# Layer norm's scaling on ScalarE and the weight sums on VectorE, in a fused attention and feed forward kernel

### What is the reference?

```python
# x: (16, 4096, 1024) f32; 16 heads of 64; windows of 256 rows at a step of 128
qkv = x @ W_qkv + b_qkv
# in each window the scores are 64 x 64 (features by features)
attn = softmax(einsum('bhndw,bhnew->bhnde', qw, kw) * 64 ** -0.5)
o = einsum('bhnde,bhnew->bhndw', attn, vw)      # 16 windows x 256 rows = 4096 rows
x = layernorm(x + o @ W_out + b_out)            # no gain, no bias, eps 1e-5
# weights are int32 in -127..127, times 1/127; hidden size 3072
h = silu(x @ (w_gate / 127).T) * (x @ (w_up / 127).T)
x = layernorm(x + h @ (w_down / 127).T)
```

### Which lines change?

Layer norm's scaling moves from VectorE to ScalarE: as scale and bias of an activation, once into the bfloat16 copy (attention stage only) and once in place. For that VectorE makes minus the mean and GpSimd multiplies it with the root. The small layer norm buffers become four deep, and the residual input xr three deep in the attention stage. The five sums of a weight block move from GpSimd to VectorE, three in one step and two in the next, between the copies of q and of k; their stores stay in GpSimd's queue. GpSimd's own instructions after the roots are two bias adds together. Some buffers are laid out anew, the first loads of the feed forward are issued a little apart from each other, and ScalarE waits for the last stores of both bfloat16 buffers before the feed forward, as the silu buffers now lie there.

```diff
 # GpSimd
             def root(r):
+                k = r % 4
                 g.wait_ge(s_mv, r + 1)
-                if r >= 2:
-                    g.wait_ge(s_norm, r - 1)
-                g.tensor_scalar(veps[:, r % 2, :], mv[:, r % 2, 1:2], EPS, None, ALU.add).then_inc(s_veps, 1)
+                g.tensor_scalar(veps[:, k, :], mv[:, k, 1:2], EPS, None, ALU.add).then_inc(s_veps, 1)
...
+                g.tensor_tensor(nmr[:, k, :], nmean[:, k, :], rstd[:, k, :], ALU.mult).then_inc(s_nmr, 1)
...
                 if i >= 2:
                     for r in (2 * (i - 2), 2 * (i - 2) + 1):
                         root(r)
-                        if r + 2 < NRT:
-                            add_bias(r + 2)
+                    for r in (2 * (i - 2) + 2, 2 * (i - 2) + 3):
+                        if r < NRT:
+                            add_bias(r)
                 p = (i - 3) // 2
                 if 0 <= p < NP:
                     if i % 2 == 1:
                         if p + 1 < NP:
                             raw_load(p + 1)
-                        for k in range(3):
-                            weight_sum(p, k)
                     else:
-                        for k in range(3, 5):
-                            weight_sum(p, k)
                         sums_store(p)
 # SyncE
-            xr_load(0)
-            xr_load(1)
+            for r in range(XR):
+                xr_load(r)
             for r in range(NRT):
-                if r + 2 < NRT:
-                    xr_load(r + 2)
+                if 1 <= r and r + XR - 1 < NRT:
+                    xr_load(r + XR - 1)
                 q.wait_ge(s_norm, r + 1)
                 q.dma_start(y1_h.ap()[128 * r:128 * (r + 1), :], y1[:, r % 3, :]).then_inc(s_y1st[r % 3], 16)
 # VectorE
+            def weight_sum(p, k):
+                w11, w12, w21, w22 = (raw[:, p % 2, e, :, d, :] for e in range(2) for d in range(2))
+                one, two, op = ((w11, w12, ALU.add), (w11, w22, ALU.add), (w21, w22, ALU.add),
+                                (w21, w11, ALU.subtract), (w12, w22, ALU.subtract))[k]
+                if k == 0:
+                    v.wait_ge(s_raw[p % 2], 16 * (p // 2 + 1))
+                    if p:
+                        v.wait_ge(s_wst, 64 * p)
...
                 if j is not None:
                     qk_evac(j, 0)
-                if i >= 3:
-                    normalize(2 * (i - 3) + 1)
+                p = (i - 3) // 2
+                if 0 <= p < NP:
+                    for k in range(3) if i % 2 == 1 else range(3, 5):
+                        weight_sum(p, k)
                 if j is not None:
                     qk_evac(j, 1)
 # ScalarE
+            def normalize(r):
+
+                a.wait_ge(s_nmr, r + 1)
+                if r < NRT:
+                    if r >= 2:
+                        a.wait_ge(s_y1bst[r % 2], 16 * (r // 2))
+                    a.activation(y1b[:, r % 2, :], y1[:, r % 3, :], AF.Identity, bias=nmr[:, r % 4, :],
+                                 scale=rstd[:, r % 4, :]).then_inc(s_y1b, 1)
+                    a.wait_ge(s_y1b, r + 1)
+                a.activation(y1[:, r % 3, :], y1[:, r % 3, :], AF.Identity, bias=nmr[:, r % 4, :],
+                             scale=rstd[:, r % 4, :]).then_inc(s_norm, 1)
...
                 if i >= 3:
-                    cast(2 * (i - 3) + 1)
+                    normalize(2 * (i - 3))
                 if 1 <= i <= NGW:
                     o_evac(i - 1, 0)
...
                 if 1 <= i <= NGW:
                     o_evac(i - 1, 1)
-                if i >= 2:
-                    cast(2 * (i - 2))
-            cast(NRT - 1)
+                if i >= 3:
+                    normalize(2 * (i - 3) + 1)
+            normalize(NRT - 2)
+            normalize(NRT - 1)
```

More of the change, by code:

```diff
@@ L45 @@
 _off = BASE
-for _name, _size in [("free", 28 * KB), ("wqkv", 48 * KB), ("x", 16 * KB), ("v", 24 * KB),
+for _name, _size in [("free", 26 * KB), ("wqkv", 48 * KB), ("x", 16 * KB), ("v", 24 * KB),
                      ("wout", 16 * KB), ("qk", 20 * KB), ("bqk", 8 * KB), ("attn", 8 * KB),
-                     ("soft", 8 * KB), ("bo", 4 * KB), ("xr", 8 * KB), ("y1", 12 * KB),
-                     ("y1b", 4 * KB), ("sg", 2 * KB), ("small", 768)]:
+                     ("soft", 8 * KB), ("bo", 4 * KB), ("xr", 12 * KB), ("y1", 12 * KB),
+                     ("y1b", 4 * KB), ("small", 768)]:
     AT[_name] = _off
     _off += _size
+XR = 3
 WD_AT = AT["x"] + 8 * KB
@@ L137, in build_program @@
     s_wo, s_ident, s_bias, s_bo = sem("wout_in"), sem("ident_in"), sem("bias_in"), sem("bo_in")
-    s_x, s_xr, s_yr = many("x_in", 2), many("xr_in", 2), many("y1r_in", 2)
+    s_x, s_xr, s_yr = many("x_in", 2), many("xr_in", XR), many("y1r_in", 2)
     s_raw, s_wst, s_wd = many("raw_in", 2), sem("w_sums_out"), many("wd_in", 8)
@@ L152, in build_program @@
                                              sem("arecip_done"), sem("a_done"))
-    s_resid, s_bn, s_mv, s_norm = sem("resid"), sem("bn_stats"), sem("mean_var"), sem("normed")
+    s_resid, s_bn, s_mv, s_nmean = sem("resid"), sem("bn_stats"), sem("mean_var"), sem("minus_mean")
     s_c1, s_csub, s_cadd, s_c22, s_c11 = (sem("M1_t"), sem("minus_C21"), sem("plus_C12"), sem("C22"),
@@ L158, in build_program @@
     s_vev, s_exp, s_oev, s_y1b = sem("v_evac"), sem("exp_done"), sem("O_evac"), sem("y1b_cast")
+    s_norm = sem("normed")
     s_a, s_b = sem("M4_copy"), sem("M5_copy")
@@ L162, in build_program @@
     s_const, s_xrb, s_veps, s_rstd = sem("consts"), sem("xr_bias"), sem("var_eps"), sem("rstd_done")
+    s_nmr = sem("minus_mean_rstd")
     s_wsum, s_ysum, s_t = sem("w_sum"), sem("y_sum"), sem("M4_minus_M5")
@@ L178, in build_program @@
     bo = at("bo", [128, D], F32, AT["bo"])
-    xr = at("xr", [128, 2, D], F32, AT["xr"])
+    xr = at("xr", [128, XR, D], F32, AT["xr"])
     y1 = at("y1", [128, 3, D], F32, AT["y1"])
@@ L188, in build_program @@
     bst = at("bst", [128, 2, 2, 6], F32, so + 384)
[L189 to L192, removed]
+    mv = at("mv", [128, 4, 2], F32, so + 480)
+    veps = at("veps", [128, 4, 1], F32, so + 512)
+    rstd = at("rstd", [128, 4, 1], F32, so + 544)
+    nmean = at("nmean", [128, 4, 1], F32, so + 576)
+    nmr = at("nmr", [128, 4, 1], F32, so + 608)
+    nhalf = at("nhalf", [128, 1], F32, so + 640)
     raw = at("raw", [128, 2, 2, 2, 2, 512], BF16, AT["free"])
@@ L197, in build_program @@
     yraw = at("yraw", [128, 2, 8, 512], BF16, AT["free"])
[L198 to L203, removed]
+    yd = at("y_sums_a", [128, 2, 4, 512], BF16, AT["free"] + 16 * KB)
+    yd2 = at("y_sums_b", [128, 3, 4, 512], BF16, AT["free"] + 24 * KB)
+    wa = at("wa", [128, 2, 4, 2, 512], BF16, AT["free"] + 36 * KB)
+    wb = at("wb", [128, 2, 3, 2, 512], BF16, AT["free"] + 52 * KB)
+    ca = at("ca", [128, 2, D], F32, AT["free"] + 64 * KB)
+    cb = at("cb", [128, D], F32, AT["xr"] + 8 * KB)
     cc = at("cc", [128, 2, D], F32, AT["x"])
@@ L206, in build_program @@
     h = at("h", [128, 24, D], BF16, H_AT)
[L207 to L210, removed]
+    sg21, sg12, sg11, sg22 = (at(f"sg{n}", [128, 512], BF16, AT["y1b"] + k * KB)
+                              for k, n in enumerate((21, 12, 11, 22)))
     unit = [es.enter_context(nc.psum_tensor(f"unit{i}", [128, D], F32)) for i in range(4)]
@@ L217, in build_program @@
     down_ps = [bank_x, bank_y, bank_z, bank_v]
-    y_of = {1: yd[:, 1], 2: yraw[:, 0, 0:4], 3: yd[:, 2], 4: yd[:, 0], 5: yraw[:, 1, 4:8], 6: yd2[:, 0],
-            7: yd2[:, 1]}
+    y_of = {1: yd[:, 1], 2: yraw[:, 0, 0:4], 3: yd2[:, 0], 4: yd[:, 0], 5: yraw[:, 1, 4:8], 6: yd2[:, 1],
+            7: yd2[:, 2]}
     y11, y12, y21, y22 = yraw[:, 0, 0:4], yraw[:, 1, 0:4], yraw[:, 0, 4:8], yraw[:, 1, 4:8]
@@ L239, in raw_load @@
                 g.dma_start(raw[:, p % 2], wgu_h.ap()[p]).then_inc(s_raw[p % 2], 16)
[L241 to L249, removed]
             def sums_store(p):
@@ L260, in y_sum @@
                 dst, one, two, op = ((yd[:, 0], y21, y11, ALU.subtract), (yd[:, 1], y11, y22, ALU.add),
-                                     (yd[:, 2], y12, y22, ALU.subtract), (yd2[:, 0], y11, y12, ALU.add),
-                                     (yd2[:, 1], y21, y22, ALU.add))[k]
+                                     (yd2[:, 0], y12, y22, ALU.subtract), (yd2[:, 1], y11, y12, ALU.add),
+                                     (yd2[:, 2], y21, y22, ALU.add))[k]
                 g.tensor_tensor(dst, one, two, op).then_inc(s_ysum, 1)
@@ L269, in add_bias @@
             def add_bias(r):
-                g.wait_ge(s_xr[r % 2], 16 * (r // 2 + 1))
-                g.tensor_tensor(xr[:, r % 2, :], xr[:, r % 2, :], bo[:, :], ALU.add).then_inc(s_xrb, 1)
+                g.wait_ge(s_xr[r % XR], 16 * (r // XR + 1))
+                g.tensor_tensor(xr[:, r % XR, :], xr[:, r % XR, :], bo[:, :], ALU.add).then_inc(s_xrb, 1)
             def root(r):
+                k = r % 4
                 g.wait_ge(s_mv, r + 1)
-                if r >= 2:
```

(69 more changed lines are left out.)

### What does the profiler show before the change?

One profiled execution on the slowest core, in us unless ns is written; L12 is line 12 of the kernel. 1 busy time (PEld: TensorE's weight loads), 2 busy tenths in 40 slices (PEclk: granted clock), 3 DMA queues, 4 the chain that ended last, 5 costly groups with the idle time before them and its releaser, 6 DMA issues.

```text
span 2620.9 us, 39885 instructions; the slowest of 8 cores (2602.5 to 2620.9 us)
## 1 busy us (share of the span) xinstructions
PE 2496.9 (95%) x14336; PEld 1158.5 (44%) x14336; DVE 1628.0 (62%) x1764; ACT 608.5 (23%) x810; POOL 827.9 (32%) x611
## 2 busy tenths in 40 slices
PE   6998889899959999999999999999999999999998
PEld 2444444444424444444444444444444444444443
DVE  1476657667646666766665675667566566756653
ACT  0222222222213301320330132033013203302320
POOL 2146566656452223113222211321221142122210
PEclk9999999999979999999999999999999999999999
DMA  9376676675659553452445445244444524443422
GB/s 177 69 205 187 205 195 198 200 210 173 182 177 245 173 145 129 157 170 100 157 151 136 136 150 172 97 156 157 137 137 153 161 105 160 147 144 132 152 79 89
DMA packets 154912, 406.32 MB, mean 155 GB/s; under 512 B 76000, under 2 KB 77024, under 8 KB 139104
## 3 DMA queue, kind: packets, MB, share of 16 engines
q10 hardware_dynamic: 27648, 176.17, 20.4%
q1 hardware_dynamic: 112704, 169.40, 20.2%
q0 software_dynamic: 14368, 58.20, 11.0%
HBM read 317.23 MB, written 105.91 MB: 161 GB/s over the span
## 4 chain that ended last, share of the span: by engine, by line
PE 76%; DMA 7%; POOL 6%; DVE 4%; issue 4%; ACT 1%; SPq 1%; DVEq 0%; POOLq 0%; ACTq 0%
PE unit L558 44%; PE unit L632 25%; DMA xr<-x 6%; POOL wsum L249 3%; PE unit L517 2%; PE unit L447 2%; DVE y L730 1%; PE unit L460 1%; DMA wqkv_bf<-wqkv 1%; POOL xr L271 1%; PE unit L435 1%; ACT y1b L825 1%; DVE bst L721 1%; DVE y L716 1%; POOL rstd L279 0%
## 5 line engine op out<-in xcount | busy, mean ns | idle before, releaser
L632 PE MATMUL unit<-wd_bf,h 128*128 128x512 bf16 x3072 | 664.3, 379 | 0.0
L335 POOL TENSOR_TENSOR ca<-ca,cb 128x1024 f32<-128x1024 f32 x96 | 227.4, 2369 | 855.7 <-ACT cb L881 855.7
L632 PEld LDWEIGHTS unit<-wd_bf,h 128*128 128x128 bf16 x3072 | 300.6, 98 | 362.5
L558 PE MATMUL unit<-yraw,wa 128*128 128x512 bf16 x1536 | 366.1, 382 | 14.3 <-ACT ca L875 8.3
L730 DVE TENSOR_SCALAR y<-y,mv,rstd 128x1024 f32<-128x1024 f32 x128 | 266.3, 2080 | 165.9 <-POOL rstd L279 165.6
L558 PE MATMUL unit<-y_sums_a,wa 128*128 128x512 bf16 x1536 | 362.8, 379 | 1.0 <-DVE y L716 1.0
L558 PE MATMUL unit<-y_sums_b,wb 128*128 128x512 bf16 x1536 | 347.2, 379 | 0.0
L716 DVE TENSOR_TENSOR y<-unit,xr 128x1024 f32<-128x1024 f32 x128 | 156.4, 1222 | 271.8 <-PE unit L632 217.1
L765 DVE TENSOR_TENSOR cc<-unit,ca 128x1024 f32<-128x1024 f32 x96 | 117.5, 1224 | 265.0 <-POOL ca L335 265.0
L517 PE MATMUL unit<-wout_bf,attn_out 128*128 128x512 bf16 x1024 | 240.7, 396 | 9.1 <-DVE k_tm L667 9.1
L558 PEld LDWEIGHTS unit<-yraw,wa 128*128 128x128 bf16 x1536 | 150.8, 98 | 197.9 <-issue 18.6
(11 more groups left out here) (60 smaller groups left out, 2300.2 us busy)
## 6 DMA issues: line engine op xcount, KB each, us to landing
wa<-wa_scr ACTq DMA_DIRECT2D x96, 1024.0 KB, 5.2
wb<-wb_scr ACTq DMA_DIRECT2D x96, 768.0 KB, 4.7
xr<-x SPq DMA_DIRECT2D x64, 512.0 KB, 4.7
y_scr<-y SPq DMA_DIRECT2D x64, 512.0 KB, 3.8
xr<-y_scr SPq DMA_DIRECT2D x64, 512.0 KB, 3.2
out<-y SPq DMA_DIRECT2D x64, 512.0 KB, 2.7
y1b_scr<-y1b SPq DMA_DIRECT2D x64, 256.0 KB, 3.4
raw<-wgu POOLq DMA_DIRECT2D x12, 1024.0 KB, 8.9
```

Of the source, the lines that this page charges most:

```text
L335: g.tensor_tensor(ca[:, i % 2, :], ca[:, i % 2, :], cb[:, :], ALU.subtract).then_inc(s_t, 1)
L558: mm = t.matmul(bank[:, 512 * gu:512 * (gu + 1)], w[:, 128 * dc:128 * (dc + 1)], y_of[m][:, dc, :], start=begin and dc == 0, stop=dc == 3, ...
L632: mm = t.matmul(down_ps[rt % 4][:, 512 * k:512 * (k + 1)], h[:, hc, 128 * rt:128 * (rt + 1)], wd[:, hc, 512 * k:512 * (k + 1)], start=(hc ...
```

### What were the times without the change?

| what | before |
|---|---|
| median of three runs | 2619.56 us |
| the profiled execution, its time | 2622.43 us |
| its span on the slowest core | 2620.9 us |
| spans of all cores | 2602.5 to 2620.9 us |
| busy share TensorE / VectorE / ScalarE / GpSimd | 95% / 62% / 23% / 32% |
| TensorE busy in 300 to 400 us (attention) | 83.71 us of 100 |
| TensorE busy in 700 to 800 us (attention to feed forward) | 61.91 us of 100 |
| TensorE busy in 800 to 1030 us (feed forward) | 230.00 us of 230 |
| granted TensorE clock in the same three stretches | 0.89, 0.80, 1.00 of full speed |

### What happened to the run time?

New time over old: 1.0619, so slower.

The changed kernel took 2782.2 us (median of four runs: 2780.72, 2781.8, 2782.59 and 3222.35 us), the kernel before 2621.59 us beside it (2618.03, 2619.56, 2623.62 and 2701.61 us). The ratio is 1.0619 (medians of the rest, 2781.8 to 2619.56 us), 95% interval 1.0602 to 1.0637. The profiled execution's span is 2780.7 us on the slowest core, 159.8 us more than before.

The account below looks back on a forecast made before the run. TensorE has no gap from the feed forward's second group on, so only attention, the step to the feed forward and the tail could change. Terms +176, -46, about -15 and +1 make +115 us: 2730 us, range 2685 to 2780.

Parts of the forecast that it names:

- The main cause: Attention, VectorE's first sum of a block: waits until all stores of the block before land, delaying k's copy and the projection; +176 us.
- The other side: Attention: stores land before VectorE asks, no stall forms, the whole 60 us are won, 2560 us; faster by over 0.2%: 8%.
- Eleven stalls of 16 us: Attention, every second step: bank free at 28.5 us after a projection's end, TensorE there at 12.3; 11 stalls, +176 us.
- That the second bias add, with its load of x, is what the stores wait for: GpSimd's queue in attention: x landed at 12.5 us, bias added at 15, four stores issued at 17.5, last landed at 25.
- Less 46 us of excess: Attention, the 22 steps with stalls: today's excess, put down to weight sums in GpSimd's queue, goes; 46 us off the sum.
- Less about 15 us at the step to the feed forward: Between attention and feed forward: the change wins about 15 us there.
- The tail: End of the kernel: the change costs 1 us there.

### Why the prediction named the cause and still missed the time

It forecast 2730 us with a range up to 2780, and 89% for slower, from a sum of +115 us. The kernel took 2782.2 us, and the spans differ by 159.8 us: direction and mechanism were right, and the sum was 45 us short. The steps that failed are three of its terms. The first weight block's wait for its own load and the slow clock behind every stall (a wait of TensorE for the copy of k) stood at nothing and measured 19.1 and 20.2 us; the 15 us to be won at the step to the feed forward came to 1.0. Against them, 57.7 us of an old loss went, where the sum had 46.

**The main cause: VectorE waits for stores that GpSimd issues too late. Right.** The sums are single buffered, so the first sum of a block must wait until the stores of the block before have landed. On GpSimd that wait came a whole step later. On VectorE it stands between the copies of q and k, and the next projection needs the bank that the copy of k frees. The change left the stores in GpSimd's queue behind two roots and two bias adds that wait for loads of x. VectorE waited 185.0 us for them in eleven steps, and TensorE 194.7 us for the copy of k, where it had waited 9.1 us. With only GpSimd's DMA issues moved to the head of their steps, and the sums still on VectorE, the kernel took 2599.9 us and VectorE's wait was 15.8 us.

**The other half of the change, the scaling on ScalarE, does not cost the time.** The prediction did not name it as a rival. With the scaling alone the kernel took 2609.92 and 2610.57 us; with the sums alone 2754.96 and 2766.21 us.

**The other side, that the stores land in time and the whole 60 us are won (2560 us). Not seen.** With the DMA issues moved the stores did land almost in time, and the one run was some 20 us faster than the kernel before, not 60.

**Eleven stalls of 16 us. Right, in part by luck.** They measured 13.96 to 17.86 us, 178.1 in all against the forecast 176. In one of 17.43 us, counted from the end of the projections, the stores start at 19.7 us and not at 15, because the load of x took 9 us and not 4.5. It was in flight beside the next block's load of 1 MB; that this is the reason was not tested. The last store then landed 4.4 us behind its issue and not in the 7.5 us that the sum allowed (with the 9.2 us that the prediction itself names, its landing would have been at about 26 us and not at 25). The two errors nearly cancel.

**That the second bias add, with its load of x, is what the stores wait for. True of the changed kernel, but too simple.** With the stores ahead of the second add the stalls fell only to 11.8 us on average and the kernel to 2737.28 us: the first add then waited for its own load of x.

**What a stall costs beyond its length. Left out, 20.2 us.** In one stall the granted clock of TensorE was 0.61 while it waited and 0.58 in the first 4.5 us of the next projection, on average near the lower of its two levels (1.2 and 2.4 GHz), and that projection took 8.76 us instead of 7.08. The Trainium skill, page "TensorE: Matmul & The Clock Gate", section "What's actually happening", says that the clock follows how busy the engine has been; this trace agrees. Behind all eleven stalls the projections took 20.2 us more than at 7.08.

**Less 46 us of excess that the steps had before. Too small, and its reason not shown.** The 22 steps with the eleven stalls lost 140.6 us where the forecast was 176 - 46 = 130; the stalls and the slow projections make 198.3, which leaves 57.7 us of the old excess gone. The 46 does not follow from the prediction's own figures either: 22 steps at 400/19 - 19.35 us are 37 us. It put the excess down to the five sums on GpSimd. With the sums left there and the scaling on ScalarE the same 22 steps took 460.6 us, 17.3 less than before; with the sums on VectorE and the DMA issues moved, 453.9. In one long step of the kernel before, GpSimd stood 13.87 us for a load of x, and only behind that add came three sums of 6.27 us and the next root.

**The first block. Left out, 19.1 us.** The forecast counted eleven stalls, for blocks that have one before them. The first block waits too, for its own load: it is issued at the end of step 2 and VectorE wants it in step 3, 17.1 us of wait. With that load at the head of step 2, steps 2 to 4 took 38.70 us, as before the change (38.94).

**Less about 15 us at the step to the feed forward. Wrong in sum, 1.0 won.** The last steps did win 22.3 us, but from the last projections to ScalarE's first copy 21.3 us were lost. A term was missing from the sum: with the silu buffers moved, ScalarE now waits for the last store of bfloat16 rows too, and that store runs beside the loads of the down weights. It took 14 us; with those loads held back it took 3.7, and TensorE's wait fell from 25.0 to 14.6 us.

**The tail: +1 us forecast, -0.1 measured** over all that follows the first copy. The stretches as measured, 1.2 to the projections of step 2, then 19.1 + 140.6 - 22.3 + 21.3 - 0.1, make the 159.8 us.

### What carries over to other kernels?

Moving work to a faster engine moves its waits with it: the five sums became three times as fast, and a buffer's reuse that GpSimd could wait for without harm became a stall of TensorE, since VectorE's next instruction frees a bank. Before such a move, follow the release of each buffer back to the instruction that issues it, and look at what stands ahead of that in its queue. The repair was not on the engine that waits: the same sums on VectorE ran in 2599.9 us when the loads and stores were issued ahead of the instructions that wait. With the stores alone moved ahead, right behind a load of 1 MB on the same queue, the kernel still took 2714.67 us.

### What did the runs show that was not expected?

A store's time to landing was set less by its size than by what had been issued just before. Between 200 and 740 us the 512 KB store of sums took 4.9 us to land in the changed kernel, 17.7 us when it was issued right behind a load of 1 MB from the same queue, and 6.7 us when that load went out a step earlier (medians). The last 256 KB store of bfloat16 rows, from another queue, took 14 us beside the loads of the down weights and 3.7 us ahead of them.
